# Three attentions: the values' product moved inside the keys' product, the first head's maxima spread over both, half of the shifts moved down, the last heads dealt anew

### What does this kernel compute?

```python
def attention(q, k, v, causal):          # each (1250, 8, 64)
    logits = einsum('thd,shd->hts', q, k) * 64 ** -0.5
    if causal: logits = where(tril, logits, -inf)
    att = softmax(logits, axis=-1)
    return einsum('hts,shd->thd', att, v).reshape(1250, 512)

xn, xt = ln(x, ns_w, ns_b), ln(x, nt_w, nt_b)
s = attention(xn @ Wq + bq, xn @ Wk + bk, xn @ Wv + bv, False) @ Wo + bo
t = xt + attention(xt @ Tq + cq, xt @ Tk + ck, xt @ Tv + cv, True) @ Tp + cp
x = x + attention(s @ Cq + dq, t @ Ck + dk, t @ Cv + dv, False) @ Co + do
x = x + gelu(ln(x, nm_w, nm_b) @ W1 + b1) @ W2 + b2
```

### What was edited?

The keys' product is made as its first three tiles (features 0 to 127, which hold heads 0 and 1), then the ten tiles of the values' product, then the keys' last nine tiles. ScalarE and VectorE read them out in the same order, and the DMA that lays out head 0's operands waits for the first three tiles alone. Head 0's maxima are dealt over 14 spots: behind the values' tiles 2 to 9 and behind six of the keys' tiles. So that scores and maxima stay clear of the keys' banks, the score banks become 7, 0, 1, 2 and the maxima's 5, 6; scores that first use banks 0 to 2 wait until the keys there are read. The fourth 32-bit buffer of exponentials moves from the scratch tile, where the values' rows stand, into the page of the 16-bit ones, whose ring goes from 7 to 6. In a head, the second half of the next head's shifts moves from two units after the maxima are complete to four, and the first scores wait for the first half alone. In each attention's last head the units are dealt "dve", "wide", "dve" throughout. The calls with `part=(0, 1)` for "tk" and "ck" on VectorE are as for "sk" and are cut.

```diff
@@ -59,7 +59,7 @@
 QK_SCALE = HD ** -0.5
 MASKED = -60000.0
 MASK_GAIN = 2048.0
-R32, R16 = 4, 7
+R32, R16 = 4, 6
 AHEAD = 4
 PAGE = 5160
 EXPERTS = 4
@@ -154,8 +154,10 @@
             return page[p][:, 0:KD * N].bitcast(F16).rearrange("p (s k n) -> p s k n", s=2, k=KD)
 
         def exps32(x, v, w):
-            at = RANK[v] % R32 * 500
-            return scratch[0:P, at:at + w]
+            at = RANK[v] % R32
+            if at == R32 - 1:
+                return page[x["p"]][0:P, R16 * PROB:R16 * PROB + w]
+            return scratch[0:P, at * 500:at * 500 + w]
 
         def exps16(x, v, w, part):
             at = (2 * (v % R16) + part) * (PROB // 2)
@@ -394,8 +396,9 @@
             at["u0"], at["b0"], at["a0"], at["h0"], at["p0"] = u0, b0, a0, h0, p0
             nu, nm = len(at["units"]), len(at["maxima"])
 
-            at["first"] = [list(range(nm * (j - 3) // (NT - 3), nm * (j - 2) // (NT - 3))) if j >= 3 else []
-                           for j in range(NT)]
+            spots = [("v", j) for j in range(2, NT)] + [("k", i, c) for i in (1, 2) for c in range(NC)]
+            at["first"] = {spot: list(range(nm * m // len(spots), nm * (m + 1) // len(spots)))
+                           for m, spot in enumerate(spots)}
 
             at["ends"] = {max(u for u in range(nu) if at["units"][u][0] == c): c for c in range(NC)}
 
@@ -406,11 +409,12 @@
             busy = [e for e in range(nu) if at["early"][e]]
             inner, outer = (("wide", "low") if at["causal"] else ("wide", "dve", "wide", "low")), ("dve", "wide", "dve")
             at["by"] = [inner[(u - busy[0]) % len(inner)] if busy[0] <= u <= busy[-1] else outer[u % 3] for u in range(nu)]
+            at["last_by"] = [outer[u % 3] for u in range(nu)]
             u0, b0, a0, h0, p0 = u0 + nu * H, b0 + NC * H, a0 + nm * H, h0 + H, p0 + NC * H // 2
 
         BY, RANK, WIDE = [], [], []
         for at in ATT:
-            BY += at["by"] * H
+            BY += at["by"] * (H - 1) + at["last_by"]
         for n, by in enumerate(BY):
             RANK.append(sum((b == "dve") == (by == "dve") for b in BY[0:n]))
             WIDE.append(sum(b == "wide" for b in BY[0:n]))
@@ -418,7 +422,7 @@
                    for x in ATT]
         E_TWINS = (twin[0], twin[3])
         BASE = 16
-        S_BANKS, M_BANKS, O_BANKS = (0, 1, 6, 7), (2, 5), (3, 4)
+        S_BANKS, M_BANKS, O_BANKS = (7, 0, 1, 2), (5, 6), (3, 4)
         NS = len(S_BANKS)
 
 
@@ -544,8 +548,8 @@
 
             def attention_operands(a):
                 x, nu = ATT[a], len(ATT[a]["units"])
-                sp.wait_ge(f_lo, f_split(x["n"] + "k"))
-                sp.wait_ge(f_act, f_read(x["n"] + "k"))
+                sp.wait_ge(f_lo, LOWS[x["n"] + "k"][0] + 2 * NC)
+                sp.wait_ge(f_act, F_TILES[x["n"] + "k"][0] + 2 * NC)
                 if a == 0:
                     sp.wait_ge(sp_io, 48)
                 load_operands(x, 0, 0)
@@ -925,7 +929,26 @@
                 pe.wait_ge(f_lo, f_split({"s": "xn", "t": "cq", "c": "to"}[n]))
                 if n != "c":
                     f_gemm(n + "q", [(n + "q", x)], [])
-                f_gemm(n + "k", [(n + "k", x)], [])
+                key_tiles(n + "k", x, 0, 1)
+
+            def key_tile(name, xp, i, c):
+
+                n0, w = CH[c]
+                pe.wait_ge(f_act, F_TILES[name][0] + i * NC + c + 1)
+                for k in range(KD):
+                    for s, r in ((0, 0), (0, 1), (1, 0)):
+                        mm = pe.matmul(bank[c][:, 0:w], slot(name)[:, s, k, i * 128:(i + 1) * 128],
+                                       split(xp)[:, r, k, n0:n0 + w], start=(k == 0 and s == 0 and r == 0),
+                                       stop=(k == KD - 1 and s == 1))
+                mm.then_inc(f_mm, 1)
+
+            def key_tiles(name, xp, first, end):
+
+                pe.wait_ge(w_split, SPLIT_AT[name])
+                for i in range(first, end):
+                    for c in range(NC):
+                        key_tile(name, xp, i, c)
+
             def attention(a, x, source):
                 units, nu, nm = x["units"], len(x["units"]), len(x["maxima"])
                 firsts = {min(u for u in range(nu) if units[u][0] == c) for c in range(NC)}
@@ -962,6 +985,8 @@
                     c, pieces = units[u]
                     n = x["u0"] + h * nu + u
                     b = score_bank("unit", n)
+                    if u == min(v for v in range(nu) if units[v][0] == 1):
+                        pe.wait_ge(m_sh, 2 * (x["h0"] + h) + 2)
                     bank_free("unit", n)
                     todo = []
                     for s, n0, w, at, diagonal in pieces:
@@ -1009,7 +1034,7 @@
 
                 def small_loaded(i, par):
                     pe.wait_ge(small_ld[par], 32 * (4 * a + 1) + 32 * i)
-                    pe.wait_ge(m_sh, 2 * (x["h0"] + 2 * i + par) + 2)
+                    pe.wait_ge(m_sh, 2 * (x["h0"] + 2 * i + par) + 1)
 
                 def values_loaded(i, par):
                     pe.wait_ge(v_ld[par], 16 * (4 * a + 1) + 16 * i)
@@ -1052,6 +1077,13 @@
                             turn(after[0], after[2])
 
 
+                def first_maxima(*spot):
+
+                    for e in x["first"].get(spot, []):
+                        if e == 0:
+                            big_loaded(0, 0)
+                        maxima(0, 0, e)
+
                 t0 = T_TILES[x["n"] + "v"][0]
                 pe.wait_ge(w_split, SPLIT_AT[x["n"] + "v"])
                 for j in range(NT):
@@ -1062,16 +1094,21 @@
                                            slot(x["n"] + "v")[:, r, k, :], start=(k == 0 and m == 0),
                                            stop=(k == KD - 1 and m == 2))
                     mm.then_inc(t_mm, 1)
-                    for e in x["first"][j]:
-                        if e == 0:
-                            pe.wait_ge(f_act, f_read(x["n"] + "k"))
-                            big_loaded(0, 0)
-                        maxima(0, 0, e)
-                turn(0, 0)
+                    first_maxima("v", j)
+                key = x["n"] + "k"
+                for i in range(1, KD):
+                    for c in range(NC):
+                        key_tile(key, source, i, c)
+                        first_maxima("k", i, c)
+                        if (i, c) == (KD - 1, 1):
+                            turn(0, 0)
                 pe.wait_ge(t_ev, t_read(x["n"] + "v"))
                 pe.wait_ge(eight, a + 1)
                 small_loaded(0, 0)
                 for u in range(AHEAD):
+                    b = S_BANKS[USE["unit", x["u0"] + u] % NS]
+                    if b < NC:
+                        pe.wait_ge(f_act, F_TILES[key][0] + (KD - 1) * NC + b + 1 + NC)
                     scores((0, 0, 0), u)
                 head_loop(head)
                 tail(x, [(4, turn_rows)])
@@ -1112,8 +1149,8 @@
                 act.activation(t_dst, bank[c][:, 0:w], func, bias=bias, scale=scale)
                 act.activation(hi_dst, bank[c][:, 0:w], func, bias=bias, scale=scale).then_inc(f_act, 1)
 
-            def f_evac(name, dst, scale, bias, func=ACT.Identity):
-                with act.Fori(0, KD) as i:
+            def f_evac(name, dst, scale, bias, func=ACT.Identity, part=(0, KD)):
+                with act.Fori(*part) as i:
                     for c, (n0, w) in enumerate(CH):
                         f_tile(name, i, c, w, t32[:, c, 0:w], dst(0, i, n0, w), func, scale, bias(i))
 
@@ -1280,17 +1317,19 @@
             x = ATT[0]
             act.wait_ge(eb_ld, 32)
             f_evac("sq", page_of(7), 1.0 / SF, lambda i: vsp[:, bass.ds(i, 1)])
-            f_evac("sk", page_of(3), 1.0 / SF, lambda i: vsp[:, bass.ds(i + KD, 1)])
+            f_evac("sk", page_of(3), 1.0 / SF, lambda i: vsp[:, bass.ds(i + KD, 1)], part=(0, 1))
             act.wait_ge(sp_io, 48)
             value_highs(x, 0)
+            f_evac("sk", page_of(3), 1.0 / SF, lambda i: vsp[:, bass.ds(i + KD, 1)], part=(1, KD))
             exponentials(x)
             f_evac("so", page_of(1), 1.0 / SF, lambda i: vsp[:, bass.ds(i + 2 * KD, 1)])
             f_evac("cq", page_of(2), 1.0 / SF, vecs("cq_b"))
 
             x = ATT[1]
             f_evac("tq", page_of(1), 1.0 / SF, lambda i: vtp[:, bass.ds(i, 1)])
-            f_evac("tk", page_of(6), 1.0 / SF, lambda i: vtp[:, bass.ds(i + KD, 1)])
+            f_evac("tk", page_of(6), 1.0 / SF, lambda i: vtp[:, bass.ds(i + KD, 1)], part=(0, 1))
             value_highs(x, 1)
+            f_evac("tk", page_of(6), 1.0 / SF, lambda i: vtp[:, bass.ds(i + KD, 1)], part=(1, KD))
             exponentials(x)
             act.wait_ge(small_ld[1], 32 * 8)
             act.dma_start(page[1][:, 0:KD * N], xt_d).then_inc(back, 16)
@@ -1303,8 +1342,9 @@
             x = ATT[2]
             act.wait_ge(f_mm, F_TILES["to"][1])
             act.dma_start(page[5][0:P, 0:NT * D], xl_d).then_inc(back, 16)
-            f_evac("ck", page_of(1), 1.0 / SF, vecs("ck_b"))
```

(32 more changed lines are left out.)

### What did one profiled run look like?

How to read it: one execution, slowest core, us unless ns; L and a number is a source line. 1 busy time by engine, 2 the same in 40 slices (tenths; PEclk the granted TensorE clock), 3 DMA queues, 4 the chain that set the end, 5 groups by cost and what they waited for, 6 DMA issues and landing times.

```text
span 2022.8 us, 41958 instructions
## 1 busy us (share of the span) xinstructions
PE 1725.3 (85%) x13975; PEld 1118.3 (55%) x13975; DVE 1109.2 (55%) x1798; ACT 829.4 (41%) x1474; POOL 1016.2 (50%) x1091
## 2 busy tenths in 40 slices
PE   3699999879995797898988988888889898749998
PEld 2456566535554454666654556664556666425565
DVE  6565565530049447787833367663578786583200
ACT  2233333422110643666654435552356666145400
POOL 5676666531300412788884026774058888694000
PEclk9899999989996599999999999999999999859999
DMA  4576666410001411112112012323111212221000
GB/s 112 154 188 163 162 177 162 106 47 21 21 0 49 170 42 33 42 38 53 43 38 57 14 38 55 71 58 115 48 46 40 52 28 53 94 76 32 0 26 25
DMA packets 79618, 139.05 MB, mean 69 GB/s; under 512 B 31200, under 2 KB 37122, under 8 KB 78712
## 3 DMA queue, kind: packets, MB, share of 16 engines
q1 hardware_dynamic: 40828, 76.68, 15.1%
q0 software_dynamic: 35840, 41.15, 7.8%
q10 hardware_dynamic: 2800, 19.20, 2.5%
HBM read 93.18 MB, written 12.80 MB: 52 GB/s over the span
## 4 chain that ended last, share of the span: by engine, by line
PE 66%; DVE 17%; DMA 5%; issue 4%; POOL 3%; ACT 2%; SPq 1%; DVEq 1%; ACTq 0%; POOLq 0%
PE twin L740 20%; PE twin L975 7%; PE twin L768 6%; DVE mxs L1656 6%; PE twin L1003 5%; PE twin L818 5%; PE twin L945 4%; PE twin L841 4%; PE twin L824 3%; PE twin L1061 3%; PE twin L890 3%; POOL pages L709 2%; DMA pages<-pages 2%; DVE pages L1648 2%; DVE pages L1668 2%
## 5 line engine op out<-in xcount | busy, mean ns | idle before, releaser
L740 PE MATMUL twin<-pages,slots 128*128 128x500 f16 (+1 forms) x2304 | 420.9, 346 | 33.8 <-issue 7.2
L709 POOL TENSOR_TENSOR pages<-scratch,pages 125x500 f16<-125x500 f32 x336 | 373.8, 1122 | 28.3 <-ACT pages L1252 9.0
L975 PE MATMUL twin<-pages 128*125 128x500 f16 (+7 forms) x1312 | 327.4, 349 | 55.2 <-DVE pages L1668 35.8
L1656 DVE TENSOR_REDUCE mxs<-twin 125x1 f32<-125x500 f32 (+2 forms) x544 | 327.2, 640 | 86.3 <-PE twin L945 85.4
L740 PEld LDWEIGHTS twin<-pages,slots 128*128 x2304 | 227.3, 99 | 227.5 <-issue 52.8
L707 POOL CAST pages<-scratch 125x500 f16<-125x500 f32 x240 | 143.8, 599 | 377.3 <-ACT scratch L1247 376.9
L1365 DVE TENSOR_TENSOR pages<-scratch,pages 128x500 f32 (+1 forms) x180 | 131.5, 741 | 250.3 <-ACT pages L1113 243.7
L680 POOL DMA_INDIRECT pages<-proj_d,turns x160 | 198.7, 1242 | 110.3 <-PE twin L824 58.1
L660 POOL TENSOR_SCALAR stage<-stage 128x512 f32<-128x512 f32 x113 | 81.0, 717 | 304.0 <-DMA stage<-in_spinT 154.3
L945 PE MATMUL twin<-pages 128*125 128x500 f16 (+3 forms) x624 | 178.7, 346 | 40.3 <-DVE mxs L1656 29.9
L975 PEld LDWEIGHTS twin<-pages 128*125 128x125 f16 (+1 forms) x1312 | 135.5, 140 | 68.6 <-issue 41.4
(11 more groups left out here) (195 smaller groups left out, 2437.8 us busy)
## 6 DMA issues: line engine op xcount, KB each, us to landing
pages<-pages SPq DMA_DIRECT2D x144, 156.2 KB, 3.0
pages<-in_eaT SPq DMA_DIRECT2D x40, 250.0 KB, 5.4
stage<-in_m1T SPq DMA_DIRECT2D x16, 256.0 KB, 3.2
stage<-in_m2T SPq DMA_DIRECT2D x16, 256.0 KB, 2.6
pages<-pages SPq DMA_DIRECT2D x12, 317.4 KB
turns<-pages SPq DMA_DIRECT2D x12, 317.4 KB
stage<-in_wihT SPq DMA_DIRECT2D x12, 256.0 KB, 3.2
stage<-in_whhT SPq DMA_DIRECT2D x12, 256.0 KB, 2.7
```

The source lines that it names most:

```text
L709: pool.tensor_tensor(exps16(x, n, w, 1), exps32(x, n, w), exps16(x, n, w, 0), ALU.subtract).then_inc(p_low, 1)
L740: mm = pe.matmul(bank[c][:, 0:w], slot(u)[:, s, k, bass.ds(i * 128, 128)], split(xp)[:, r, k, n0:n0 + w], start=(m == 0), stop=(m == len(t ...
L975: mm = pe.matmul(o, l, r, start=(m == 0), stop=(m == len(todo) - 1), skip_group_check=True)
L1656: dve.tensor_reduce(mxs[:, par, t:t + len(pieces), k0 // 500], b[0:P, 0:len(pieces) * w].rearrange("p (a n) -> p a n", a=len(pieces)), AX. ...
```

### How long did it take before?

| | us |
|---|---|
| median of three runs | 2037.54 |
| lowest, highest | 2029.85, 2039.68 |
| the profiled execution's own time | 2024.57 |
| its span | 2022.8 |

### What did the forecast say?

TensorE was taken as the attentions' busiest engine, with time to be had where it stands still. Start 23, changes of heads 15 and last heads 8 sum to 46 us: 2037.5 - 46 = 1991.5, say 1992 us, range 1976 to 2014.

### Did it help?

The changed kernel took 1974.18 us (median of four runs, 1973.42 to 1980.3); the kernel before took 2033.69 us beside it. The profiled executions differ by 51 us only (spans 2022.8 and 1971.7 us), because the profiled one of before (2024.57 us) was itself faster than the median of its kernel.

The account below looks back on a forecast made before the run.

Parts of the forecast that it names:

- The changes of heads: Next head's first scores wait about 1.4 us for the second shift; 21 changes, 29 us at most, half counted: 15 us.
- The clock: Through the attentions, denser TensorE granted 0.93 of its clock instead of 1.00: costs 58 us, gives 2050 us; slower 0.03.
- The start: At the three attentions' starts, TensorE's 30.5 us idle falls to about 2.5 us per attention: gain 23 us.
- The last heads: Each attention's last head, GpSimd's load dealt evenly: ScalarE becomes the limit at 25 us; 3 us each, 8 in all.
- The ring of six: In the attentions, the shallower ring should never be waited for, since scores are issued only four units ahead.

Follow-up runs that it names:

- one run: Changed kernel with the second half of the shifts made two units after the maxima, first scores still waiting for the first half alone: 1984.86 us, ratio 0.9775.
- the three kernels with these waits: The kernel before (2033.69 us), it with the new start, banks and buffers alone (2013.86 us), and the changed kernel with the shifts put back (1997.02 us).
- the five kernels without the waits: Changed kernel (1974.18 us); it with both halves early (1984.86), last heads put back (1987.7), or big transfer later (1965.78); kernel before with shifts' change alone (2007.82).

### Why was the prediction right in direction and wrong in size?

The kernel was forecast at 1992 us, 46 us shorter (range 1976 to 2014 us), and took 1974 us, 59.5 us shorter (ratio 0.9715, interval 0.9674 to 0.9756). The main cause of the gain is the shifts' change: the first scores of the next head no longer wait for the second half of its shifts, the maxima that VectorE writes for them. Put back alone, it made the changed kernel 22.8 us longer; made alone in the kernel before, it made that 21.3 us shorter. Second comes the new start, with its banks and buffers, which took 15 us off the kernel before when made without the two others; third the dealing of the last heads, which put back alone made the changed kernel 13.5 us longer. Together that is 51 us by medians of separate comparisons, each good to a few us; by the ratios the three come to 2.77% of the time, of 2.85% measured.

**The changes of heads were sized at 15 us; here the prediction failed.** It took half of a seen wait of 1.4 us at 21 changes, because VectorE still has the same work. That half was about right for the direct part: in the first attention 8.4 us of waits for the second half over six changes went, and the waits for the low parts behind them grew from 7.7 to 12.2 us; a head with the clock at full fell from 31.2 to 30.5 us, 0.7 us, 15 us for 21 of them. What it left out is TensorE's granted clock. Before, the seven heads of the three attentions had 37.6 us at half clock; after the change 3.4 us. Of the 37.6, 17.1 us lay in stretches that began 2.8 to 3.9 us behind the first shift at a change of heads, where the short wait is. These went with the wait: they were 30.7 us with the old shifts put back into the changed kernel, 3.4 us with the shifts' change alone in the kernel before, and none in the changed kernel. A head with 3.4 us at half clock took 32.9 us against 31.2. The other 20.5 us opened the three attentions' first heads, and belong to the start: with the shifts' change alone they were 27.3 us. From head 0 to head 1 took 29.2, 20.7 and 30.4 us before and 28.0, 20.7 and 28.1 us after, 3.5 us in all. So the heads' 26.8 us are an estimated 15 us of shorter waits, 8 us of clock at the changes of heads (half of 17.1) and 3.5 us of the start's.

**The clock was named as the strongest way to a slower kernel, with the wrong sign.** The fear was that a denser TensorE would be granted 0.93 of its clock. The opposite happened: after the short waits and the old start went, the clock stayed at 1.00 through these heads of the first and third attention, and over the whole execution it was 0.946 instead of 0.941. The trace of before held the hint: heads of 32.9 us with the clock at 0.95 stood beside heads of 31.2 us at 1.00, in a loop that was busy for 28 of its 31 us. The Trainium skill ("TensorE: Matmul & The Clock Gate", What's actually happening) describes a gate that is set by how busy TensorE has been of late; the traces agree in direction, with 17.1 us at half clock behind the waits before and none after. Each kernel was traced in one execution, and the runs don't give the exact condition: of the heads of before, all with the same wait, only some had a stretch at half clock, and which ones had it changed with the start.

**The start was sized at 23 us; it gave 7.4 us in the traces (8.7, 1.9 and -3.2), some 3.5 us more in the first heads' opening, and 15 us when made alone.** The mechanism was right where nothing stood in the way: in the first attention 8.7 us against 9.0 forecast. In the second, 4.5 us of idle time stayed instead of the 2.5 assumed (2.2 for maxima behind the keys' low parts, 1.9 for the first shift, 0.5 for the values), and a stretch of the queries' product was at half clock. In the third the forecast was 9.1 us shorter and it became 3.2 longer. The new order asks for head 0's operands 18 us earlier within the stage (12 us behind its beginning instead of 30), while a 2.5 MB transfer by ScalarE was in flight. The last of them took 13.5 us to land and TensorE waited 8.2 us. With that transfer issued behind the values' product the stage fell from 76.9 to 66.0 us, 7.7 us below the 73.7 of the kernel before, and the kernel took 1965.8 us. The step that failed was to take the operands as there on time: in the kernel before, the big transfer was over 10 us before they were asked for, so no wait showed.

**The last heads were sized at 8 us and gave 11.2 us in the trace, 13.5 us when put back alone.** GpSimd was the limit, as said: 28.6 of 33 us busy before, 18.6 of 28.6 after. ScalarE was to become the limit at 25 us; it is busy for 23.4, and the head takes 28.6 us with its ends.

**The ring of six was right.** No wait for it shows, and with the new banks and buffers but the old shifts and last heads the first attention's heads took 219.8 us, as before.

**Where the misses met.** Against the traces the start was sized 16 us too large, the changes of heads 12 too small and the last heads 3 too small, and 7.4 us in the products between the attentions were not in the sum: 51 us where the sum had 46. That these nearly cancel is luck. The rest of the 18 us between 1992 and 1974 is the base: the sum was taken off 2037.5 us, while the traced execution that all its rows describe took 2024.6 us. Of the products, the first attention's output product and the third's queries' product behind it ran at 1.00 instead of 0.94 of the clock. In the second attention's output product TensorE waited 0.7 us for ScalarE instead of 3.7; before, VectorE had waited 10.2 us there for a reload by DMA. Why that wait went was not tried.

### What carries over to other kernels?

A short wait of TensorE that returns in every round can be worth more than its length when the trace shows the granted clock at half in some of the rounds: see where in the round these stretches begin, compare the rounds with the clock at full to those without, and count both parts. When work is moved forward, look at what the DMA engines carry at the new place, not at the old one; a transfer that hid behind other work may now stand in front of the one small copy that everything waits for. And judge a variant by its stages, not its total: here one run's total pointed to a cause that its stages did not bear out.

### What did the runs show of the hardware that was not expected?

Waits of TensorE of about 1.4 us, once in some 31 us (22 us in the second attention) and with small ones between, went together with stretches at half of its clock (1.2 instead of 2.4 GHz). In the three kernels with these waits every such stretch in the seven heads behind the opening of head 0, 21 in all, began 2.1 to 4.3 us behind the shift at a change of heads; they summed to 17.1, 30.7 and 30.7 us, against 0 to 6.8 us in the five kernels without the waits. Of four copies of 156 KB within on-chip memory, which land in about 3 us by themselves, the last took 13.5 us beside one transfer of 2.5 MB issued 11 us earlier from another engine's queue.
